# Ending each stage with a barrier that GpSimd enters without a drain

## The chip, the core and the metric

The kernel runs on one core of a Trainium2 chip. The metric is the device time of one execution in microseconds. Before the change it is 782.55 us, the median of 3 runs (782.31 to 783.13).

## The reference

The input is 32 sequences of 64 tokens, 256 numbers each, so 2,048 tokens. All is float32. `x` goes through four parts, each added to it:

```
x = x + L0_xattn(layernorm(x), ctx, ctx)    # 8 heads; proj_o(query - attended)
x = x + L0_ffn(layernorm(x))                # 16 experts of 176, each token goes to 2; and one shared expert of 352
x = x + L1_xattn(layernorm(x), ctx, mask)   # one head over the context, masked rows come out as zero
x = x + L1_ffn(layernorm(x))                # 32 experts of 96, each token goes to 6; and one shared expert of 192
```

## The kernel before

The kernel is written engine by engine: each of the five engines (PE is TensorE, DVE is VectorE, ACT is ScalarE, POOL is GpSimd, SP is SyncE) has its own list of instructions, and the lists meet only through semaphores. The 2,048 tokens are 16 tiles of 128, which stay in `x_all` throughout. `program` runs six blocks (`nc.Block()`), one after the other:

1. `setup` (L244): constants, zeroed rows, the attention weights.
2. `attend_heads` (L619): the first attention, the shared expert of the first layer and its router. For each tile GpSimd scatters the normed rows with indirect DMAs into one list per expert in HBM (L513, `router_pool_send`), 2 for each tile.
3. `experts` (L1038), first layer: 48 tiles of 128 listed rows are loaded, multiplied by their expert's weights, scaled and scattered by GpSimd with one indirect DMA each (L1231, `send`).
4. `attend_masked` (L1271): the second attention, shared expert and router; GpSimd sends 6 indirect DMAs for each tile (L513).
5. `experts` (L1038), second layer: 128 tiles, one indirect DMA each (L1231).
6. `finish` (L1583): the six results of each token are added to `x` and stored.

The experts need the lists of all tokens and the next attention needs the results of all experts, so a block begins when all of the one before it is done. At its end each engine branches to a common piece, and there is an all-engine barrier: ACT, PE, DVE and SP each run a drain that counts up a `gather` semaphore; POOL runs a drain of its own, waits for `gather` to be 4, and counts up a `release` semaphore on which the four others wait. POOL's last instructions before the barrier wait for the semaphores of all its indirect DMAs (`router_pool_wait_all`, L520; the loop at L1236).

Five of the six blocks are followed by `m.phase.end()` (the call stands in `program`). It gives back the semaphores that the block took, which has two lines:

- L128, `clear_and_free_semaphores`: two instructions on POOL, a drain that carries the range of semaphores that are to be reset, and a clear of that range (`EVENT_SEMAPHORE_RANGE_CLEAR`). In the built program the ranges hold 4, 66, 59, 63 and 59 semaphores.
- L129, `all_engine_barrier`: a second barrier, built as the first.

Of the kernel before, what the change touches and what calls it, by code (L numbers as in the profile page):

```python
# [37 lines left out]
class Layer:  # L38


    def __init__(self, n, experts, top, f, fchunk, bias, shared, fs):
        self.n, self.experts, self.top, self.f, self.fchunk = n, experts, top, f, fchunk
        self.row = D + 2 * experts + 2 * bias
        self.places, self.weights = slice(D, D + 2 * experts, 2), slice(D + 1, D + 2 * experts, 2)
        self.bias = bias
        self.shared, self.fs = shared, fs
        self.full = TOKENS * top // P
        self.tiles = self.full + experts
        self.zero_row = experts * LIST
        self.list_rows = self.zero_row + P  # L50
        self.out_rows = TOKENS * top + 1
# [17 lines left out]
def wait_reuse(eng, sem, tile, lag, each=1):  # L69

    if not isinstance(tile, int) or tile - lag >= 0:
        eng.wait_ge(sem, (tile - lag + 1) * each)
# [44 lines left out]
class Phase:  # L117
# [8 lines left out]

    def end(self):
        self.nc.clear_and_free_semaphores(self.taken)  # L128
        self.nc.all_engine_barrier()  # L129
        self.taken = []  # L130


def program(nc, a, out):
    ctx = ExitStack()
    with ctx:
# [46 lines left out]
        m.sem_zero_lists = sem("zero_lists")  # L182

        setup(nc, m, a)
        m.phase.end()
        with nc.sbuf_tensor("bias_in", [P, 16 * 352], F32) as m.bias_in:
            attend_heads(nc, m, a)
            m.phase.end()
            experts(nc, m, LAYERS[0])
            m.phase.end()  # L190
        attend_masked(nc, m, a)
        m.phase.end()
        experts(nc, m, LAYERS[1])
        m.phase.end()
        finish(nc, m, out)


# [36 lines left out]
def setup(nc, m, a):  # L234

    ctx = ExitStack()
    with ctx:
        def sem(name):
            return m.phase.take(name)
        s_att = sem("loaded_attention")  # L240
        s_zero, s_made = sem("zeroed"), sem("constants_made")
        s_zrow = sem("zero_rows_made")
        it = ctx.enter_context(nc.sbuf_tensor("iota_tmp", [P, 128], I32))
        with nc.Block() as block:  # L244

            @block.sync
            def _(sp):
                sp.wait_ge(s_zero, 1)
                for half in range(2):
                    r = slice(64 * half, 64 * half + 64)  # L250
                    sp.dma_start(m.w_att[r, :, r], a["w_att"].rearrange("i (w o) -> i w o", w=4)).then_inc(s_att, 16)
                sp.wait_ge(s_att, 2 * 16)

            @block.scalar
            def _(act):

                act.wait_ge(s_zrow, 4)
                for l in LAYERS:
                    act.dma_start(m.lists[l.n][l.zero_row:l.zero_row + P, :], m.zrow[l.n][:, :]).then_inc(m.sem_zero_lists, 16)

            @block.gpsimd
            def _(pool):
                g = nc.gpsimd
                made = [0]

                def then(op):
                    made[0] += 1
                    op.then_inc(s_made, 1)
                    pool.wait_ge(s_made, made[0])


                for l in LAYERS:
                    g.iota(m.zrow[l.n][:, D:D + 2 * l.experts].rearrange("p (e w) -> p e w", w=2)[:, :, 0].bitcast(I32), pattern=[[0, l.experts]], base=l.out_rows,
                           channel_multiplier=1).then_inc(s_zrow, 1)
                g.memset(m.mhalf[:, :], -0.5)
                g.memset(m.ident[:, :], 0.0)
                g.memset(m.ones[:, :], 1.0)
                then(g.memset(m.upper[:, :], 1.0))
                g.affine_select(out=m.ident[:, :], in_=m.ident[:, :], compare_op=ALU.not_equal, fill=1.0,
                                base=0, pattern=[[-1, P]], channel_multiplier=1)  # L280

                g.affine_select(out=m.upper[:, :], in_=m.upper[:, :], compare_op=ALU.is_gt, fill=0.0,
                                base=0, pattern=[[1, P]], channel_multiplier=-1)
                then(g.iota(it[:, 96:97], pattern=[[1, 1]], base=0, channel_multiplier=1))
                then(g.tensor_copy(m.iota_p[:, :], it[:, 96:97]))
                for l in LAYERS:
                    e = l.experts

                    numbers, tokens = it[:, 0:e], it[:, 64:64 + NT]
                    g.iota(numbers, pattern=[[1, e]], base=0, channel_multiplier=0)  # L290
                    then(g.iota(tokens, pattern=[[P * l.top, NT]], base=0, channel_multiplier=l.top))
                    g.tensor_copy(m.before[l.n][:, :], tokens)
                    g.tensor_copy(m.iota_e[l.n][:, :], numbers)
                    then(g.tensor_scalar(m.list0[l.n][:, :], numbers, float(LIST), 0.0, ALU.mult, ALU.add))

            @block.vector
            def _(dve):
                v = nc.vector
                v.memset(m.w_att[:, :, :], 0.0).then_inc(s_zero, 1)
                for l in LAYERS:  # L300
                    v.memset(m.zrow[l.n][:, 0:D], 0.0)
                    if l.bias:
                        v.memset(m.zrow[l.n][:, l.row - 2:l.row], 0.0)
                    v.memset(m.zrow[l.n][:, D + 1:D + 2 * l.experts:2], 0.0).then_inc(s_zrow, 1)
                v.memset(m.tab[:, :, :], 0)
                v.memset(m.mask8[:, :, :, :], 0)
                v.memset(m.onesf[:, :], 1.0)
# [270 lines left out]
def attend_heads(nc, m, a):  # L578
# [3 lines left out]
    with ctx:  # L582
# [33 lines left out]

        small = small_loads(m, a)
        m.small_count = len(small)
        with nc.Block() as block:  # L619

            @block.tensor
            def _(pe):
# [392 lines left out]
def experts(nc, m, l):  # L1015

    ctx = ExitStack()
    with ctx:
# [16 lines left out]
        at = sb("place_and_weight", [P, RING, 2])  # L1035
        s_at = [sem(f"places_in{i}") for i in range(RING)]

        with nc.Block() as block:  # L1038

            @block.sync  # L1040
            def _(sp):
# [10 lines left out]
                def zero_tail(end):  # L1052
                    sp.dma_start(m.lists[l.n][bass.ds(end, P), :], m.zrow[l.n][:, :]).then_inc(s_tail, 16)
# [186 lines left out]
def attend_masked(nc, m, a):  # L1240
# [4 lines left out]
    with ctx:  # L1245
# [22 lines left out]
        s_exps, s_rs, s_recip = sem("negated_exps"), sem("rsum"), sem("recip_done")  # L1268
        s_gu, s_tanh, s_silu, s_hid, s_z_ps, s_z = sem("gate_up_ps"), sem("tanh_done"), sem("silu_done"), sem("hidden_done"), sem("shared_out_ps"), sem("shared_kept")

        with nc.Block() as block:  # L1271

            @block.sync
            def _(sp):
# [294 lines left out]
def finish(nc, m, out):  # L1569

    l = LAYERS[1]
    BUFS = 4
    ctx = ExitStack()
    with ctx:
        def sem(name):
            return m.phase.take("finish_" + name)

        res = ctx.enter_context(nc.sbuf_tensor("finish_results", [P, BUFS, l.top * D], F32))
        part = ctx.enter_context(nc.sbuf_tensor("finish_sums", [P, 2, 3 * D], F32))
        s_res = [sem(f"results{i}") for i in range(BUFS)]  # L1580
        s_a, s_b, s_c, s_d = sem("six_to_three"), sem("three_to_two"), sem("two_to_one"), sem("summed")
        s_out = sem("stored")
        with nc.Block() as block:  # L1583

            @block.sync
            def _(sp):
                for t in range(NT):
                    wait_reuse(sp, s_a, t, BUFS)
                    sp.dma_start(res[:, t % BUFS, :], m.res[1][1 + t * P * l.top:1 + (t + 1) * P * l.top, :].rearrange("(p k) d -> p (k d)", k=l.top)).then_inc(s_res[t % BUFS], 16)

            @block.vector
            def _(dve):
                v = nc.vector
                for t in range(NT):
                    b, xt = t % 2, m.x[:, t, :]
                    dve.wait_ge(s_res[t % BUFS], (t // BUFS + 1) * 16)
                    wait_reuse(dve, s_d, t, 2)
                    v.tensor_tensor(part[:, b, :], res[:, t % BUFS, 0:3 * D], res[:, t % BUFS, 3 * D:6 * D], ALU.add).then_inc(s_a, 1)  # L1598
                    dve.wait_ge(s_a, t + 1)
                    v.tensor_tensor(xt, xt, part[:, b, 0:D], ALU.add).then_inc(s_b, 1)  # L1600
                    v.tensor_tensor(part[:, b, D:2 * D], part[:, b, D:2 * D], part[:, b, 2 * D:3 * D], ALU.add).then_inc(s_c, 1)  # L1601
                    dve.wait_ge(s_c, t + 1)
                    dve.wait_ge(s_b, t + 1)
                    v.tensor_tensor(xt, xt, part[:, b, D:2 * D], ALU.add).then_inc(s_d, 1)  # L1604

            @block.scalar
            def _(act):
                for t in range(NT):
                    act.wait_ge(s_d, t + 1)
                    act.dma_start(out[t * P:t * P + P, :], m.x[:, t, :]).then_inc(s_out, 16)  # L1610
                act.wait_ge(s_out, 16 * NT)
# [35 lines left out]
```

## Time and profile before

| | |
|---|---|
| median of 3 runs | 782.55 us |
| the profiled execution | 786.99 us, of which the span from the first to the last instruction is 785.2 us |
| busy share of the span | PE 77%, DVE 56%, POOL 44%, ACT 39% |
| mean granted TensorE clock | 0.88 of full speed |
| HBM | 69.29 MB read, 53.58 MB written, 156 GB/s over the span |

The profiled execution is 4.4 us longer than the median of the runs without a profile. A block's end is found in the trace by the line of its `nc.Block` statement (L244, L619, L1038 twice, L1271, L1583), where the drains, branches and semaphore instructions of the barrier are recorded; those of `m.phase.end()` have the lines L128 and L129. These are instructions of the sequencers (a `q` behind the engine's name), which the busy shares don't count.

### The profile page before, as it was taken

The numbers are of one execution on the slowest core, as the hardware profiler recorded it, in microseconds if no ns is written. First come the engines' busy times: TensorE is split into PE (matmuls) and PEld (weight loads), VectorE is DVE, ScalarE is ACT, GpSimd is POOL, SyncE is SP. The second block draws the span as 40 slices with busy tenths as digits, with TensorE's granted clock in tenths as the row PEclk, the third lists the DMA queues.
The fourth block names the chain that finished last, engine by engine and source line by source line (L and its number), as shares of the span: only waits on it lengthen the run. The fifth ranks groups of instructions, "written<-read, shape, count | busy, mean of one in ns | idle before, by whom it ended". The sixth has DMA issues, their size and how long they took to land. (4 is left out here: it accounts for less than half of the span.)

```text
span 785.2 us, 16273 instructions
## 1 busy us (share of the span) xinstructions
PE 602.6 (77%) x3754; PEld 510.3 (65%) x3755; DVE 438.9 (56%) x1625; ACT 305.3 (39%) x932; POOL 348.0 (44%) x395
## 2 busy tenths in 40 slices
PE   1799999976599898944787787539889989999300
PEld 1488888876377676733576666528778878988300
DVE  3477777652244343426777776316456546666288
ACT  2677777732144343423433433114233323434100
POOL 4133334331033243331677777705456646665400
PEclk9999999996599899985878889759999999999755
DMA  5634444400267231005767683316666756443198
GB/s 141 193 111 120 118 119 113 197 32 30 61 168 188 70 89 43 23 24 160 230 219 259 219 272 113 123 57 202 193 209 206 220 163 188 104 119 98 50 414 322
DMA packets 104743, 117.45 MB, mean 150 GB/s; under 512 B 41501, under 2 KB 90460, under 8 KB 104546
## 3 DMA queue, kind: packets, MB, share of 16 engines
q1 hardware_dynamic: 87490, 76.95, 34.2%
q0 software_dynamic: 14592, 37.30, 13.3%
q10 hardware_dynamic: 2592, 2.41, 0.9%
q8 instruction: 28, 0.46, 0.3%
q14 instruction: 41, 0.34, 0.1%
HBM read 69.29 MB, written 53.58 MB: 156 GB/s over the span
## 5 line engine op out<-in xcount | busy, mean ns | idle before, releaser
L1231 POOL DMA_INDIRECT results<-moe_y,moe_place_and_weight x176 | 172.5, 980 | 210.3 <-ACT moe_y L1161 107.9
L1104 PE MATMUL bank<-w_in,moe_rowsT 128*128 x704 | 177.1, 375 | 0.0
L513 POOL DMA_INDIRECT lists<-route_rows,route_slots x128 | 126.3, 987 | 92.7 <-DVE route_slots L495 61.0
L1104 PEld LDWEIGHTS bank<-w_in,moe_rowsT 128*128 128x128 f32 x704 | 130.9, 196 | 21.8 <-issue 2.7
L1118 PE MATMUL banks<-w_out,moe_hiddenT 96*128 (+1 forms) x448 | 130.0, 390 | 6.1 <-DVE moe_hiddenT L1194 6.0
L1097 PE MATMUL bank<-ident,moe_rows 128*128 128x128 f32 x352 | 70.6, 284 | 31.7 <-DMA moe_rows<-lists 24.7
L1144 ACT ACTIVATE moe_rowsT<-bank 128x256 f32<-128x256 f32 x176 | 66.8, 380 | 51.7 <-PE bank L1097 51.5
L1097 PEld LDWEIGHTS bank<-ident,moe_rows 128*128 128x128 f32 x352 | 50.1, 146 | 52.4 <-issue 24.4
L1118 PEld LDWEIGHTS banks<-w_out,moe_hiddenT 96*128 96x128 f32 (+1 forms) x448 | 73.2, 195 | 12.2 <-issue 8.6
L1154 ACT ACTIVATE moe_silu<-bank 128x96 f32<-128x96 f32 x128 | 32.1, 251 | 107.7 <-PE bank L1104 103.7
L1189 DVE TENSOR_TENSOR moe_hidden<-bank,moe_silu 128x96 f32<-128x96 f32 x128 | 33.0, 258 | 73.2 <-ACT moe_silu L1154 68.5
L1194 DVE COPY moe_hiddenT<-bank 96x128 f32<-96x128 f32 (+1 forms) x176 | 55.3, 314 | 25.6 <-PE bank L1111 16.3
L1201 DVE TENSOR_SCALAR moe_y<-banks,moe_place_and_weight 128x256 f32<-128x256 f32 x128 | 61.9, 483 | 9.2 <-PE banks L1118 6.2
L1111 PE MATMUL bank<-ident,moe_hidden 128*96 128x128 f32 (+1 forms) x224 | 54.3, 278 | 0.5 <-DVE moe_hidden L1189 0.4
L1183 DVE TENSOR_TENSOR moe_gate_up<-bank,bias_in 128x352 f32<-128x352 f32 x48 | 25.1, 524 | 51.7 <-PE bank L1104 51.7
L696 PE MATMUL banks<-route_hT,sw_in 128*128 128x128 f32 (+1 forms) x384 | 51.4, 296 | 1.6 <-DVE x_all L914 1.6
L696 PEld LDWEIGHTS banks<-route_hT,sw_in 128*128 128x128 f32 (+1 forms) x384 | 48.2, 199 | 1.8 <-issue 1.8
L368 POOL TENSOR_TENSOR norm_rstd<-norm_var_eps,mhalf 128x2 f32<-128x2 f32 x37 | 26.5, 715 | 51.1 <-DVE norm_var_eps L358 50.7
L1154 ACT ACTIVATE moe_silu<-moe_gate_up 128x176 f32<-128x176 f32 x48 | 16.8, 349 | 74.7 <-DVE moe_gate_up L1183 73.4
L1345 PEld LDWEIGHTS banks<-route_hT,sw_in 128*96 128x96 f32 x256 | 37.8, 199 | 1.9
L1345 PE MATMUL banks<-route_hT,sw_in 128*96 128x128 f32 x256 | 38.4, 315 | 0.0
L1417 ACT ACTIVATE masked_shared_tanh<-banks 96x256 f32<-96x256 f32 x16 | 6.1, 380 | 77.7 <-PE banks L1345 77.7
(174 smaller groups left out, 1016.3 us busy)
## 6 DMA issues: line engine op xcount, KB each, us to landing
moe_rows<-lists SPq DMA_DIRECT2D x176, 128.0 KB, 2.2
finish_results<-results SPq DMA_DIRECT2D x16, 768.0 KB, 7.3
w_in<-in_wgu SPq DMA_DIRECT2D x16, 384.0 KB
w_in<-in_w SPq DMA_DIRECT2D x16, 352.0 KB
lists<-zrow SPq DMA_DIRECT2D x32, 160.0 KB
masked_results<-results SPq DMA_DIRECT2D x16, 256.0 KB, 4.8
w_out<-in_wd SPq DMA_DIRECT2D x16, 192.0 KB
w_out<-in_w SPq DMA_DIRECT2D x16, 176.0 KB
```

Of the source, the lines that this page charges most:

```text
L513: pool.indirect_dma_start(m.lists[r.l.n][:, :], bass.IndirectOffsetOnAxis(ap=r.slot[:, t % 2, k:k + 1], axis=0), r.pay[:, t % ROWS, :], No ...
L696: last = mm(bank[0:fs, c * P:(c + 1) * P], m.sw_in[0][:, d, half * l.fs + f0:half * l.fs + f0 + fs], r.hT[:, t % 2, d, :], start=(d == 0), ...
L1097: last = nc.tensor.transpose(xT_ps[k % 2][:, c * P:(c + 1) * P], rows[:, k, c * P:(c + 1) * P], m.ident[:, :])
L1104: last = mm(gu_ps[k % 2][:, 0:2 * f], xT[:, k % 2, c, :], m.w_in[:, c, bass.ds(e * (2 * f), 2 * f)], start=(c == 0), stop=(c == DC - 1))
L1111: last = nc.tensor.transpose(hT_ps[k % 2][0:fc, c * P:(c + 1) * P], hid[:, k % 2, c * fc:(c + 1) * fc], m.ident[:, :])
L1118: last = mm(y_ps[k % 2][:, 0:D], hT[:, k % 2, c, :], w_out[:, c, bass.ds(e * D, D)], start=(c == 0), stop=(c == kc - 1))
L1144: nc.scalar.activation(xT[:, k % 2, :, :], xT_ps[k % 2][:, 0:D].rearrange("p (c n) -> p c n", c=DC), ACT.Copy).then_inc(s_xT, 1)
L1154: nc.scalar.activation(sil[:, k % 2, :], src, ACT.Silu).then_inc(s_sil, 1)
L1194: v.tensor_copy(hT[:, k % 2, :, :], hT_ps[k % 2][0:fc, 0:kc * P].rearrange("p (c n) -> p c n", c=kc)).then_inc(s_hT, 1)
L1201: v.tensor_scalar(y[:, k, :], y_ps[k % 2][:, 0:D], at[:, k, 1:2], None, ALU.mult).then_inc(s_y, 1)
L1231: pool.indirect_dma_start(m.res[l.n][:, :], bass.IndirectOffsetOnAxis(ap=at[:, k, 0:1].bitcast(U32), axis=0), y[:, k, :], None, bounds_che ...
L1345: last = mm(part[:, c, :], m.sw_in[1][:, d, first:first + fs], r.hT[:, t % 2, d, :], start=(d == 0), stop=(d == DC - 1))
```

## The change

All six blocks are opened with `no_gpsimd_drain=True`, and the barrier behind the clearing of semaphores is one of semaphores alone (`sem_only=True`):

```diff
     def end(self):
         self.nc.clear_and_free_semaphores(self.taken)
-        self.nc.all_engine_barrier()
+        self.nc.all_engine_barrier(sem_only=True)
         self.taken = []
...
-        with nc.Block() as block:
+        with nc.Block(no_gpsimd_drain=True) as block:
```

The second piece stands six times, in `setup`, `attend_heads`, `experts`, `attend_masked` and `finish` (that of `experts` serves both layers). The engines' work stands in the same order in both programs. What differs is only how a block ends. In the built programs the instructions at the end of a block and in `m.phase.end()` are, engine by engine:

```
                      before                                 after
ACT, PE, DVE, SP      drain that counts gather               drain
  (each)                                                     semaphore instruction that counts gather
                      wait for release                       wait for release
POOL                  drain
                      wait for gather, count release         wait for gather, count release
POOL, L128            drain with a range, clear of the range drain with a range, clear of the range
ACT, PE, DVE, SP,     drain that counts gather               semaphore instruction that counts gather
  L129                wait for release                       wait for release
POOL, L129            drain
                      wait for gather, count release         wait for gather, count release
```

POOL has 17 drains before and 6 after: one at the program's start and the five at L128. Each of the other engines has 12 before and 7 after, and 11 semaphore instructions more.

## Rows read from the trace of the kernel before

**Rows 1.** The page: the span, and each engine's busy time, share and instructions

```profile
span 785.2 us, 16273 instructions
...
PE 602.6 (77%) x3754; PEld 510.3 (65%) x3755; DVE 438.9 (56%) x1625; ACT 305.3 (39%) x932; POOL 348.0 (44%) x395
```

**Rows 2.** The chain that ended last, its earliest piece: start, us, what

```profile
743.89 0.06 issue
```

**Rows 3.** Line L619, end of `attend_heads`: duration min/median/max ns, first and last start us

```profile
L619 POOLq DRAIN  x1: 2681/2681/2681, 193.2 to 193.2; - x1
...
L619 DVEq DRAIN  x1: 17/17/17, 204.3 to 204.3; - x1
```

**Rows 4.** Line L1038, window 340 to 355 us, end of the first `experts`

```profile
L1038 ACTq DRAIN  x1: 506/506/506, 344.0 to 344.0; - x1
L1038 POOLq COMPARE_BRANCH  x1: 38/38/38, 348.2 to 348.2; - x1
L1038 POOLq DRAIN  x1: 3990/3990/3990, 348.3 to 348.3; - x1
```

**Rows 5.** Line L1271, end of `attend_masked`

```profile
L1271 POOLq EVENT_SEMAPHORE  x2: 17/17/17, 521.2 to 521.2; - x2
...
L1271 POOLq DRAIN  x1: 7889/7889/7889, 513.2 to 513.2; - x1
...
L1271 DVEq DRAIN  x1: 17/17/17, 516.2 to 516.2; - x1
```

**Rows 6.** Line L1038, window 715 to 745 us, end of the second `experts`

```profile
L1038 DVEq DRAIN  x1: 524/524/524, 734.3 to 734.3; - x1
...
L1038 POOLq DRAIN  x1: 2507/2507/2507, 740.4 to 740.4; - x1
```

**Rows 7.** Line L244, end of `setup`

```profile
L244 POOLq DRAIN  x1: 48/48/48, 4.8 to 4.8; - x1
...
L244 SPq DRAIN  x1: 7/7/7, 6.4 to 6.4; - x1
```

**Rows 8.** Line L1583, end of `finish`

```profile
L1583 POOLq DRAIN  x1: 34/34/34, 743.9 to 743.9; - x1
...
L1583 ACTq DRAIN  x1: 8/8/8, 785.0 to 785.0; - x1
```

**Rows 9.** Indirect DMAs by line, in each of the four blocks that have them

```profile
L513 POOL DMA_INDIRECT lists<-route_rows,route_slots x32: 956/962/1222, 46.5 to 190.3; - x32
...
L1231 POOL DMA_INDIRECT results<-moe_y,moe_place_and_weight x48: 982/983/996, 219.6 to 345.7; - x48
...
L513 POOL DMA_INDIRECT lists<-route_rows,route_slots x96: 954/960/1212, 377.0 to 510.5; - x96
...
L1231 POOL DMA_INDIRECT results<-moe_y,moe_place_and_weight x128: 977/978/996, 534.2 to 737.8; - x128
```

**Rows 10.** Windows in two of POOL's drains: busy by engine, PEclk, DMA share, GB/s

```profile
348.30:352.30 4.00, 0.00 (x0) 0.00 (x0) 0.00 (x0) 0.00 (x0) 0.00 (x0) 0.50 0.00 0
516.30:521.10 4.80, 0.00 (x0) 0.00 (x0) 0.00 (x0) 0.00 (x0) 0.00 (x0) 0.50 0.00 0
```

**Rows 11.** Line L128, the clearing, over the whole span, and then in `setup` alone

```profile
L128 POOLq DRAIN  x5: 64/146/151, 6.6 to 743.1; - x5
L128 POOLq EVENT_SEMAPHORE_RANGE_CLEAR  x5: 53/351/392, 6.7 to 743.3; - x5
...
L128 POOLq DRAIN  x1: 64/64/64, 6.6 to 6.6; - x1
```

**Rows 12.** Line L129, the barrier behind the clearing

```profile
L129 POOLq EVENT_SEMAPHORE  x10: 17/17/17, 6.9 to 743.8; - x10
...
L129 POOLq DRAIN  x5: 34/34/40, 6.8 to 743.7; - x5
```

**Rows 13.** Windows at the start of the second `experts`, columns as in the tenth group

```profile
522.00:534.00 12.00, 8.52 (x35) 7.46 (x36) 2.02 (x8) 4.48 (x11) 0.00 (x0) 0.59 0.44 121
534.00:560.00 26.00, 22.54 (x131) 20.62 (x129) 14.04 (x45) 8.79 (x30) 14.70 (x15) 0.93 0.67 201
```

More of the change, by code:

```diff
@@ L618, in attend_heads @@
         m.small_count = len(small)
-        with nc.Block() as block:
+        with nc.Block(no_gpsimd_drain=True) as block:
             @block.tensor
@@ L1036, in experts @@
         s_at = [sem(f"places_in{i}") for i in range(RING)]
-        with nc.Block() as block:
+        with nc.Block(no_gpsimd_drain=True) as block:
             @block.sync
@@ L1269, in attend_masked @@
         s_gu, s_tanh, s_silu, s_hid, s_z_ps, s_z = sem("gate_up_ps"), sem("tanh_done"), sem("silu_done"), sem("hidden_done"), sem("shared_out_ps"), sem("shared_kept")
-        with nc.Block() as block:
+        with nc.Block(no_gpsimd_drain=True) as block:
             @block.sync
@@ L1582, in finish @@
         s_out = sem("stored")
-        with nc.Block() as block:
+        with nc.Block(no_gpsimd_drain=True) as block:
             @block.sync
```

## The prediction

> **What bounds the kernel now.** The page comes first. No engine fills the 785.2 us of the span: PE is busy for 602.6 us and POOL for 348.0 [rows 1]. So the time is a sum of stages with different limits, and the change touches none of their inner work. The chain that ended last confirms that it has to be taken stage by stage: followed back from the end, it stops at 743.89 us with a piece of "issue" [rows 2], that is, at the barrier ahead of `finish`. Nothing passes a barrier, so what a barrier gives or takes shows in full in the end time, if the engine that arrives last is the one that changes. I therefore read the six block ends by line, and asked of each which engine comes last.
>
> - `setup`: POOL's drain stands at 4.8 us and takes 48 ns; SP comes at 6.4 [rows 7]. SP decides.
> - `attend_heads`: POOL's drain takes 2.68 us from 193.2, so it is over at 195.9; DVE comes at 204.3 [rows 3]. DVE decides, POOL's drain is hidden for 8.4 us.
> - First `experts`: ACT is through at 344.5. POOL has seen its last DMA land at 348.2, and then drains for 3.99 us, to 352.3 [rows 4]. POOL's drain decides.
> - `attend_masked`: DVE comes at 516.2. POOL's drain begins at 513.2, takes 7.89 us and ends at 521.1; the gathering follows at 521.2 [rows 5]. POOL's drain decides, by 4.9 us.
> - Second `experts`: DVE is through at 734.8, POOL drains for 2.51 us from 740.4 [rows 6]. POOL's drain decides.
> - `finish`: POOL's drain is over in 34 ns at 743.9, ACT comes at 785.0 [rows 8]. ACT decides.
>
> What does a long drain do? It follows the number of indirect DMAs that POOL issued in the block: 32, 48, 96 and 128 [rows 9]. From 32 to 48 it grows by 1.309 us, which is 82 ns a DMA, from 48 to 96 by 3.899 us, 81 ns a DMA. The last doesn't fit: 128 DMAs and 2.51 us, as much as 30 would take. It isn't a transfer that is awaited, because POOL has already waited on the semaphore of every one, and the DMA share in these drains is 0.00 while all engines stand idle [rows 10]. I read it as bookkeeping: POOL goes over the DMAs that it has not yet crossed off, at about 81 ns each.
>
> **The change part by part.** POOL's drain at a block's end goes.
>
> - First `experts`: POOL gathers as soon as its branch at 348.2 is through: 3.99 us, on the path.
> - `attend_masked`: the last is then DVE at 516.2 in place of POOL at 521.1: 4.9 us. The other 3.0 us of that drain lay beside DVE's work.
> - Second `experts`: 2.51 us, on the path.
> - `setup`, `attend_heads`, `finish`: nothing, since SP, DVE and ACT come last. For the second the cover is 8.4 us.
>
> Together 3.99 + 4.9 + 2.51 = 11.4 us.
>
> POOL's five drains at L129 go as well. They stand behind the clearing, with the other engines waiting, so they are on the path: 34 to 40 ns each [rows 12], and at most 0.1 us with the step to the next instruction. I take 0.06 each, 0.3 us in all; the bounds are 0.2 and 0.5.
>
> What is added: the engine that arrives last counts `gather` with an instruction of its own behind its drain. Such an instruction takes 17 ns on POOL [rows 12] and some tens of ns with its step. It is on the path only where another engine than POOL comes last, which will be at four block ends (`setup`, `attend_heads`, `attend_masked`, `finish`): I take 0.05 us each, 0.2 in all, with bounds of 0.07 and 0.4. At L129 the added ones lie beside POOL's clear, which takes 0.35 us [rows 11].
>
> What stays is the question of this change: the drain at L128, with the range of semaphores, is now the first that POOL meets after its DMAs. In the trace before, it always stands right behind a drain that has emptied the book, so its price with a full one is not shown. The bounds: from below, what it takes now, 64 to 151 ns [rows 11]; from above, the whole walk, 2.68, 3.99, 7.89 and 2.51 us [rows 3 to 6]. I take the lower end, from how its rows move. With an empty book a plain drain takes 34 to 48 ns wherever it stands [rows 7, 8, 12]. The one at L128 takes 64 ns for the 4 semaphores of `setup` and a median of 146 for the 59 to 66 of the others [rows 11], about 1.4 ns for each further semaphore. So it does a different job from the plain one: its time goes by the semaphores that it is given, and I expect it to reset them and not to ask after each DMA. This is an inference from two sizes, and is where the forecast can fail.
>
> The sum: 11.4 + 0.3 − 0.2 = 11.5 us. The profiled execution would go from 786.99 to 775.5 us, its span from 785.2 to 773.7. It stands 4.4 us above the median of the runs shown; the drains are POOL's own and need no transfer, so I take the same 11.5 us off the median: 782.55 − 11.5 = **771.0 us**, 1.5% faster.
>
> What could shift behind this: each stage starts from the same state, only earlier. The exception is TensorE's clock, which doesn't begin anew with a block. In the first 12 us of the second `experts` it was granted 0.59 on average, mostly the lower level (1.2 GHz), with PE busy for 8.5 us, and 0.93 in the 26 us after that [rows 13]. The idle time ahead of this stage gets 4.9 us shorter, and the rise may come at another point of the stage. If 2 to 3 us of those 12 change level, that is 1 to 1.5 us either way. Hence 769 to 773 for the likeliest case.
>
> A page of the Trainium skill speaks against any gain. "VectorE: DVE Perf Modes", section "The DRAIN you can't avoid", says that the boilerplate drains seen on all five engines take a constant 12 ns or so. By that the eleven drains taken from POOL would be worth 0.13 us, and the time would be 782.4 us. The trace bears it out for the drains of engines with nothing to wait for (7 and 8 ns on SP and ACT, 17 on DVE [rows 3, 7, 8]), and not for POOL after indirect DMAs.
>
> **The rivals.**
>
> *The walk moves into the drain at L128 (slower).* If that drain has to cross off the same DMAs at 81 ns each, it takes 2.68, 3.99, 7.89 and 2.51 us, 17.1 us in all, less the 0.6 us that the four take now. All of it is on the path, since it starts only when every engine has arrived. In the two `experts` that is no gain and no loss. At the end of `attend_heads` the 2.68 us lose their 8.4 us of cover, and at the end of `attend_masked` the 3.0 us that lay beside DVE are exposed. So 16.5 − 11.5 = 5.0 us more: 787.6 us. It turns at 56 ns a DMA (11.5 us over the 206 that the four walks amount to at 81 ns). For it: both are drains of the same engine, and someone has to empty the book. Against it: the 1.4 ns a semaphore, and the second `experts`, where some 98 of 128 DMAs were crossed off before the drain while their issue stayed at 0.98 us [rows 9], so the book can be emptied without such a price.
>
> *The L128 drain pays a smaller price for each DMA.* The cheapest reading of a row is 2.51 us over all 128, 20 ns a DMA. With 304 DMAs in four blocks that is 6.0 us, and the time would be 777.0.
>
> *The crossing off moves into the sends.* If L128 left the book as it is, POOL would have to make room while it issues. That costs where POOL's sends set the pace: 96 in `attend_masked`, at 81 ns, 7.8 us, so 778.8 us. Against it the same 0.98 us in the second `experts` as in the first [rows 9].
>
> *No change.* POOL's row is an image of something else that every barrier waits for, and the gathering comes no earlier: 782.4 us. The idle engines and DMA queues [rows 10] leave little that it could be. The rule of "VectorE: DVE Perf Modes" in the Trainium skill leads to the same time, since drains at 12 ns give nothing to save.
>
> **How the numbers follow.** The forecast 0.70 (769 to 773), a part paid per DMA 0.08 (774 to 782), the sends 0.03 (779), no change 0.04 (782), the walk at L128 0.15 (785 to 788). The range takes in the first and reaches over most of the second and the third: 768.5 to 779, which leaves out about 0.2. A measurement of this kernel tells about 0.2%, 1.6 us, from no change. Faster: 0.70 + 0.03 + nearly all of 0.08 = 0.80. Within 0.2%: 0.05. Slower: 0.15.
>
> **What would show it.** On the changed kernel's trace, by line: no drain of POOL at L1038, L1271 and L129; the gathering at the two `experts` some 0.1 us behind the branch that waits for the last DMA, and at `attend_masked` behind DVE's drain. The five drains at L128 still at 64 to 151 ns; there the forecast stands or falls, since 2.7, 4.0, 7.9 and 2.5 us in them would be the slower rival, and anything between the partial one. The sends at 0.96 to 0.98 us as before, or the book is emptied there. And the stages as long as before: from the first send to the last 126.1 us in the first `experts`, 133.5 in `attend_masked` and 203.6 in the second `experts` [rows 9]. If these are longer, the gain is given back inside a stage, and the prediction is wrong for a reason that I haven't priced.

## The result and the profile after

The changed kernel takes 772.43 us, the median of 13 runs (768.68 to 776.43), beside 783.13 us for the kernel before, of 13 runs (777.02 to 784.57). The ratio is formed over all runs and so is not the quotient of the two medians, which lie 10.7 us apart. It is 0.9874, with a 95% interval of 0.985 to 0.9897: 9.9 us less, between 8.1 and 11.7. The forecast of 11.5 us less is a ratio of 0.9853 and lies in the interval, near its end.

The page after, its span and its engines, answers to [rows 1]: no engine has less to do.

```profile
span 771.6 us, 16286 instructions
...
PE 601.6 (78%) x3754; PEld 510.9 (66%) x3755; DVE 438.8 (57%) x1625; ACT 305.3 (40%) x932; POOL 347.6 (45%) x395
```

The 13 instructions more are semaphore instructions and drains set against each other: 44 more of the one (11 on each of four engines), 31 fewer of the other. Line L128 after, the clearing (durations in ns as minimum, median and maximum, then the first and last start in us), answers to [rows 11]:

```profile
L128 POOLq DRAIN  x5: 65/132/141, 6.7 to 729.5; - x5
L128 POOLq EVENT_SEMAPHORE_RANGE_CLEAR  x5: 52/353/392, 6.8 to 729.6; - x5
```

This is the row on which the forecast stood or fell. The drain with a range now comes first after 32, 48, 96 and 128 indirect DMAs, and takes 141, 132, 138 and 125 ns there, no more than when a plain drain stood ahead of it (151, 146, 148 and 138 at the same four places). Line L1038 after, window 340 to 350 us, the end of the first `experts`, answers to [rows 4]:

```profile
L1038 POOLq EVENT_SEMAPHORE  x2: 17/17/17, 347.1 to 347.1; - x2
...
L1038 POOLq COMPARE_BRANCH  x1: 37/37/37, 346.9 to 346.9; - x1
```

The gathering follows 0.2 us behind the branch that waits for the last DMA; before, there were 4.1 us between the two. Line L1271 after, the end of `attend_masked`, answers to [rows 5]:

```profile
L1271 POOLq EVENT_SEMAPHORE  x2: 17/17/17, 511.8 to 511.9; - x2
...
L1271 POOLq COMPARE_BRANCH  x1: 38/38/38, 506.8 to 506.8; - x1
...
L1271 DVEq DRAIN  x1: 24/24/24, 511.7 to 511.7; - x1
```

POOL is ready at 506.8 and DVE comes last, at 511.7; the gathering stands 0.1 us behind it. Line L1038, window 715 to 735 us, the end of the second `experts`, answers to [rows 6]:

```profile
L1038 POOLq EVENT_SEMAPHORE  x2: 17/17/17, 729.3 to 729.4; - x2
...
L1038 POOLq COMPARE_BRANCH  x1: 38/38/38, 729.1 to 729.1; - x1
```

The two profiled executions compare so, in us from the start of one gathering to the next (the wait of POOL for `gather`), and for `finish` to the end of the span:

| stage, up to its gathering | before | after | difference | forecast |
|---|---|---|---|---|
| `setup` and `attend_heads` | 204.4 | 204.7 | +0.3 | 0 |
| first `experts` | 148.0 | 142.4 | −5.6 | −4.0 |
| `attend_masked` | 168.8 | 164.7 | −4.1 | −4.9 |
| second `experts` | 221.8 | 217.5 | −4.3 | −2.5 |
| `finish` | 42.3 | 42.3 | +0.1 | 0 |

The span fell by 13.6 us. The three drains account for 11.4 of it. The rest, up to 1.8 us a stage with both signs, lies inside the stages. From the first send to the last, the lengths that the prediction named, it is 125.1 us in the first `experts`, 131.9 in `attend_masked` and 202.7 in the second `experts`: 1.0, 1.6 and 0.9 less than before, and none longer. All this is no more than the same program shows from one execution to the next. Two windows show it, of the execution above and of another one of the changed kernel (the seventh experiment), each over the first two blocks. The columns are the stretch, its length, the busy time of PE, weight loads, DVE, ACT and POOL, the granted clock, and the DMAs' share and GB/s:

```profile
0.00:204.70 204.70, 167.68 (x1381) 143.96 (x1382) 119.98 (x527) 120.53 (x369) 68.46 (x105) 0.94 0.38 113
```

```profile
0.00:199.30 199.30, 162.33 (x1381) 138.79 (x1382) 120.30 (x527) 120.27 (x369) 68.46 (x105) 0.97 0.39 116
```

The same instructions, 5.4 us apart, with PE busy for 5.4 us more at a granted clock of 0.94 against 0.97. A single profile of this kernel is good for about that much in a stage. The rows of POOL's drains at the block ends repeat far better: within 8 ns at the same block end, over the kernel before and the second and third experiments.

### The profile page after: what moved, and what is told of

It reads as the page before. It is cut to its first block and busy times, and to the rows that moved or that the text cites. A ratio compares the mean times of both kernels' runs of the same rounds, so it can differ in the third digit from the quotient of the medians.

```text
span 771.6 us, 16286 instructions
## 1 busy us (share of the span) xinstructions
PE 601.6 (78%) x3754; PEld 510.9 (66%) x3755; DVE 438.8 (57%) x1625; ACT 305.3 (40%) x932; POOL 347.6 (45%) x395
```

## The experiments

The theory: POOL's plain drain goes over the indirect DMAs that POOL has not yet crossed off, at about 81 ns each, at whatever time it is asked to; the drain with a range at L128 resets the book (the list of those DMAs) without that. A DMA is called open from its issue until POOL crosses it off. The main rival: the walk, or the wait that it is in truth, only moves to where the next drain stands.

**1. The blocks alone.** The barrier behind the clearing keeps its drains.

```diff
-        self.nc.all_engine_barrier(sem_only=True)
+        self.nc.all_engine_barrier()
```

> The six blocks close without POOL's drain; the barrier behind the clearing keeps its drains. Theory (the drain with a range at L128 resets the book and asks after no DMA): 11.2 us faster than before, L128 at 65 to 150 ns, POOL's drain at L129 still 34 to 40 ns because the book is empty by then. Rival (L128 leaves the book as it is and only passes it by): POOL's plain drain at L129 then takes the walk, 2.7, 4.0, 7.9 and 2.5 us, all on the path, and the kernel is some 5 us slower than before.

Measured: 770.04 us against 782.89, ratio 0.9844 (0.9806 to 0.9882), so 12.2 us faster (9.2 to 15.2). Line L129 of this kernel:

```profile
L129 POOLq DRAIN  x5: 43/48/51, 6.6 to 723.8; - x5
```

A plain drain of POOL behind the clearing finds nothing to do, though no plain drain came since the DMAs. So the clearing has emptied the book, with its drain at its own price (65 to 146 ns here) and its clear no longer than before (at most 392 ns). Which of these two instructions empties it is not separated by any run. This edit alone brings the whole gain that can be measured.

**2. The barrier alone.** The kernel before, with only `sem_only=True`.

> Only the barrier behind the clearing is one of semaphores; the blocks close as before. Theory: POOL's five drains at L129 were 34 to 40 ns each, so 0.2 to 0.5 us faster, which can't be told from no change (ratio 0.999 to 1.000). Rival (this barrier carries a good part of the gain): 2 us or more.

Measured: 782.24 us against 782.89, ratio 0.9991 (0.9964 to 1.0019). It can't be told from no change, as the 34 to 40 ns of its five drains said [rows 12].

**3. A plain drain put back behind the block's barrier.** The changed kernel with one line more:

```diff
     def end(self):
+        self.nc.gpsimd.drain()
         self.nc.clear_and_free_semaphores(self.taken)
```

> The changed kernel with one plain drain of POOL put back ahead of the clearing, behind the barrier of the block. Theory (the drain is POOL going over its DMAs, 81 ns each, whenever it is asked to): the drain takes 2.7, 4.0, 7.9 and 2.5 us there, all on the path, 17 us over the changed kernel and about 5 us slower than before. Rival (the drain waits for something that passes with time): at the ends of attend_heads and attend_masked it starts 11 and 3 us later than before, so it is short there, near 0.05 and under 5 us, and the kernel comes out no slower than before.

Measured: 789.07 us against 782.89, ratio 1.0092 (1.0062 to 1.0122), so 7.2 us slower than before (4.9 to 9.6). The new drain has the line L128 in this kernel; one row for each of the four windows at the ends of the blocks that send:

```profile
L128 POOLq DRAIN  x1: 2676/2676/2676, 200.5 to 200.5; - x1
...
L128 POOLq DRAIN  x1: 3985/3985/3985, 345.5 to 345.5; - x1
...
L128 POOLq DRAIN  x1: 7890/7890/7890, 513.8 to 513.8; - x1
...
L128 POOLq DRAIN  x1: 2510/2510/2510, 738.7 to 738.7; - x1
```

Within 5 ns these are the drains of before [rows 3 to 6], although at the end of `attend_heads` this one starts 10.8 us after POOL has seen its last DMA land (its branch in this kernel stands at 189.7 us). A wait for something that passes would have been over. So it is work, done when it is asked for. What the cover was worth follows from their rows: the same four drains are 11.4 us of the path where two of them are hidden in whole or in part, and 17.1 us behind the barrier. The times fit that: 9.9 us gained by the change and 7.2 lost here are 17.1. In its price this is also the slower rival of the prediction: 5.0 us over the kernel before in the forecast, 4.9 to 9.6 measured.

**4. Drains halfway.** The kernel before, with two plain drains added inside blocks:

```diff
                         router_pool_send(nc, pool, m, r, n, i - 3, range(half, l.top))
+                    if i - 3 == NT // 2 - 1:
+                        pool.drain()
...
                                             y[:, k, :], None, bounds_check=l.out_rows - 1, oob_is_err=False).then_inc(s_out[k], 16)
+                    if l.n == 1 and isinstance(t, int) and t == RING - 1:
+                        pool.drain()
```

> The kernel before, with two plain drains of POOL more: in attend_masked behind the sends of the eighth tile, and in the second experts behind the sixteenth send. Theory (81 ns for each DMA that isn't crossed off): 48 DMAs are left at the end of attend_masked, and its last drain takes 3.98 us in place of 7.89. At the end of the second experts 112 are left; if the book is emptied whenever it holds 98, as 2.51 us for 30 of 128 suggests, 14 remain and the drain takes 1.2 us. Rival for the first (a price by elapsed time or by the block): 7.9 us stays. Rival for the second (20 ns a DMA): 2.2 us.

Its time was taken once, 785.62 us, and says nothing here. The last drain of `attend_masked` (L1273 in this kernel) and that of the second `experts` (L1038, window 700 to 745 us):

```profile
L1273 POOLq DRAIN  x1: 3974/3974/3974, 511.8 to 511.8; - x1
```

```profile
L1038 POOLq DRAIN  x1: 9197/9197/9197, 732.0 to 732.0; - x1
```

The first is as expected: 48 DMAs left, 3.97 us. The second missed both numbers. 9.20 us is 1.31 more than 96 DMAs took before [rows 5], 82 ns for each of the 16 more, so with 112 nothing had been crossed off during the block, while with 128 some 98 had (the 2.51 us of [rows 6] are what 30 take). The book is therefore not emptied at 98; it is emptied when it is full, somewhere above 112. That moment stands in the trace. POOL's 113th send of the second `experts`, DVE's 114th tile and POOL's 114th send, in the kernel before (start, duration, and in brackets the idle time ahead of it and what ended it):

```profile
716.04 0.98 POOL L1231 DMA_INDIRECT results<-moe_y,moe_place_and_weight  x1 [1.52 <-DVE moe_y L1201]
716.11 0.48 DVE L1201 TENSOR_SCALAR moe_y<-banks,moe_place_and_weight 128x256 f32<-128x256 f32 x1
...
719.85 0.98 POOL L1231 DMA_INDIRECT results<-moe_y,moe_place_and_weight  x1 [2.84 <-DVE moe_y L1201]
```

and the 114th send in this kernel, whose book was emptied after 16:

```profile
710.12 0.98 POOL L1231 DMA_INDIRECT results<-moe_y,moe_place_and_weight  x1 [0.44 <-issue]
```

The 114th send is the first of before that would make more than 113 open DMAs. The row names DVE as what ended its wait of 2.84 us, but DVE had finished the tile at 716.59, 3.26 us ahead of the send. With nothing else to wait for, a send follows its tile by 0.86 us, as the 113th does. In the fourth kernel, with 97 open, the 114th does so too; in every other kernel here it stands 3.2 to 3.4 us behind its tile. So POOL made room, about 98 DMAs in 2.4 us, some 24 ns each, where a plain drain takes 81.

The two added drains themselves don't fit the theory. At 81 ns they would take 4.0 us for 48 DMAs and 1.4 for 16. Their lines, L1452 in `attend_masked` and L1234 in the second `experts`:

```profile
L1452 POOLq DRAIN  x1: 10490/10490/10490, 432.7 to 432.7; - x1
```

```profile
L1234 POOLq DRAIN  x1: 3520/3520/3520, 554.7 to 554.7; - x1
```

Part of this is that POOL's last sends were still running when the drains began, until 437.0 and 555.9 us. But from there the drains still last 6.1 and 2.3 us, 2.2 and 0.9 more than the walk. Here transfers were under way, with a DMA share of 0.50 to 0.78 in these windows, where it was 0.00 in the drains at the block ends [rows 10]. So 81 ns a DMA are shown only for DMAs that have all landed; what the rest goes to in the middle of a stage stays open.

**5 and 6. Fewer clearings.** If the clearing is not needed at every block end, the rest of what stands between two blocks can go too. Both kernels here are the changed one with fresh semaphores in place of some clearings: the fifth leaves out three calls, the sixth the one behind `attend_masked` as well:

```diff
         setup(nc, m, a)
-        m.phase.end()
         with nc.sbuf_tensor("bias_in", [P, 16 * 352], F32) as m.bias_in:
             attend_heads(nc, m, a)
-            m.phase.end()
             experts(nc, m, LAYERS[0])
             m.phase.end()
         attend_masked(nc, m, a)
         m.phase.end()
         experts(nc, m, LAYERS[1])
-        m.phase.end()
```

> The changed kernel with the semaphores cleared only twice, behind the first experts and behind attend_masked; the other three clearings and their barriers are left out, and the later blocks take fresh semaphores. Theory (a clearing with its barrier costs 0.85 to 0.9 us from the block's gathering to the next block's first instruction, of which the first in setup 0.45): three fewer are worth 2.0 to 2.2 us, 0.3% under the changed kernel. POOL's book holds 80 DMAs at the first clearing and 96 at the second, so no send has to make room but the one in the second experts, as before. Rival (the next block's start waits for something else than the clearing): no difference from the changed kernel.

> The same with one clearing, behind the first experts. Theory: 0.85 us less for the clearing, but the book is not emptied ahead of the second experts: with 96 DMAs in it from attend_masked, the 18th send of the second experts finds it full at 113 and crosses off 98 in 2.4 us, and the 116th does so again. No plain drain is left to take the rest. If POOL has the slack, the time is that of two clearings less 0.9 us; if not, up to 2.4 us more than that, so between 0.9 us under and 1.5 us over it. Rival (the book is tied to the semaphores and not to a number of DMAs): only one send takes long, the 114th, as before.

**7. The changed kernel again**, beside these two on the same chip.

> The changed kernel once more, beside the two with fewer clearings on the same chip. Theory: ratio to the kernel before 0.985 to 0.990 as in the first comparison.

Measured, against 782.81 us for the kernel before: two clearings 769.83, ratio 0.9828 (0.9783 to 0.9873); one clearing 768.16, ratio 0.9826 (0.9785 to 0.9867); the changed kernel 770.41, ratio 0.9853 (0.9818 to 0.9888). Both beat the kernel before, and both medians lie below the changed kernel's, by 0.6 and 2.3 us, but the intervals overlap: that they beat the changed kernel is not shown, and the 2.0 to 2.2 us expected of three clearings fewer are neither confirmed nor refuted.

The sixth kernel still tells two things. Its one clearing, line L128:

```profile
L128 POOLq DRAIN  x1: 248/248/248, 341.8 to 341.8; - x1
```

It covers 129 semaphores and follows 80 DMAs. From the 64 ns for 4 semaphores [rows 11] that is 1.5 ns for each further one: the price of the drain goes by the semaphores also where 80 DMAs are open. The other is where POOL makes room. DVE's 18th tile of the second `experts` and the 18th send:

```profile
548.86 0.48 DVE L1197 TENSOR_SCALAR moe_y<-banks,moe_place_and_weight 128x256 f32<-128x256 f32 x1
...
552.13 0.98 POOL L1227 DMA_INDIRECT results<-moe_y,moe_place_and_weight  x1 [2.20 <-issue]
```

With the 96 of `attend_masked` in the book, the 18th send is the one that finds 113 open. It stands 2.79 us behind its tile; in the other kernels, but for the fourth with its drain just ahead, the 18th stands at most 1.23 us behind. (The idle time alone would not tell: in the first three experiments the 17th send sits idle for 2.1 to 2.3 us, for a tile that comes late.) So the number counts, across blocks and whatever their semaphores, as expected. The second time was expected at the 116th send and came at the 114th, which is where the rival had its only one:

```profile
702.20 0.98 POOL L1227 DMA_INDIRECT results<-moe_y,moe_place_and_weight  x1 [2.82 <-DVE moe_y L1197]
```

That is 96 sends later, so the book held 113 again only if the first time 96 were crossed off, as many as came from `attend_masked`, and not 98. That time cost about 1.9 us, 20 ns each. What ends the crossing off is not settled.

## Why the prediction was right, and where it missed

**Which engine comes last.** Borne out at the three block ends where POOL's drain decided: POOL's gathering follows its own branch in the two `experts`, and DVE in `attend_masked`.

**The sum.** 11.4 us for three drains, 11.5 with the small terms, against 9.9 measured (8.1 to 11.7); the changed kernel taken again gave 11.5 (8.8 to 14.2). The first experiment shows that closing the blocks carries it, the second that the barrier's share is below what can be measured; the forecast's 0.1 us for the small terms is neither confirmed nor refuted.

**The drain with a range stays cheap.** This was the step argued from two sizes. It is now shown three ways: 125 to 141 ns after 32 to 128 DMAs, an empty book behind the clearing (experiment 1), and 248 ns for 129 semaphores (experiment 6). That this drain is what resets the book was argued, and it may as well be the clear right behind it. The rival in which the walk moves there needed 2.5 to 7.9 us, and a plain drain at this place does take them (experiment 3): the gain hangs on a clearing that empties the book without the walk.

**What a plain drain does.** 81 ns for each DMA that isn't crossed off, confirmed at 48 in place of 96 and at 112. That it waits for no transfer at a block's end is confirmed by the drain that took as long 10.8 us later. With transfers under way it takes longer than that (experiment 4), which the prediction did not need.

**The step that missed.** The prediction said that in the second `experts` the DMAs were crossed off "while their issue stayed at 0.98 us", so that "the book can be emptied without such a price". The 0.98 us [rows 9] is the duration of the DMA instruction, and the price isn't in it: it stands as idle time ahead of one send, 2.4 us, and the profile put it down to DVE. It changed nothing in the forecast, because the changed kernel makes room at the same send as before. But it is not free in either: POOL follows at its shortest gaps, 0.30 us, to the end of the block and doesn't catch up. Its last send stands 3.06 us behind DVE's last tile before and 3.16 after, beside 1.95 in the fourth kernel, which makes no room; so by this comparison about 1.1 us of the time of both goes to it. The rival in which the crossing off moves into the sends was judged with it, and priced at 81 ns a DMA where 20 to 24 were found. The sixth kernel, which makes room twice, came out no slower than the fifth, as far as their intervals tell.

**The lengths of the stages.** Forecast as unchanged, but for 1 to 1.5 us in the second `experts` by the clock. They moved by up to 1.8 us against the forecast, in either direction, in stages whose start has no such reason too; the profile of the same kernel taken again moved by 5.4 us in the first 200.

## What to carry to other kernels

Before pricing an instruction by its kind, look at its rows one by one: thirteen of POOL's seventeen drains here took under 0.2 us and four took 2.5 to 7.9 us, and which of them counted was decided by who came last at each barrier. When a long piece of housekeeping is removed, look at the next instruction that could inherit it, and put that to the test by itself: here a plain drain put back behind the barrier turned 10 us of gain into 7 us of loss. A wait that the profile puts down to a producer is not yet the producer's; the end of the producer's instruction tells, and so does a run without the suspected cause.

## What the runs showed of the hardware

A plain drain of GpSimd costs about 81 ns for each indirect DMA that it has issued and not yet crossed off, also 10.8 us after the last has landed: 2.68 us for 32, 3.97 to 3.99 for 48, 7.89 for 96, 9.20 for 112. In the middle of a stage, with transfers under way, it took longer, 10.49 us for 48 and 3.52 for 16, of which 6.1 and 2.3 lie behind GpSimd's last send. In these kernels up to 113 are open; the send that would exceed this starts 2.4 us late, and 1.9 us late in the one case where 96 of another block were in the book. A drain that carries a range of semaphores goes by the length of the range, 64 ns for 4 and 248 ns for 129, and behind it and its clear nothing is left to cross off: a plain drain there took 43 to 51 ns.

The Trainium skill, "VectorE: DVE Perf Modes", section "The DRAIN you can't avoid", gives about 12 ns for the boilerplate drains of all five engines, and says that they come from the preamble and postamble. The drains here stand at the ends of the kernel's own blocks. Those of other engines with nothing ahead of them come near the figure (7 and 8 ns on SP and ACT [rows 7, 8]), and GpSimd's behind indirect DMAs do not, so the 782.4 us that the prediction worked out by it are not what was measured (772.43).
